# One-core expert layer: deeper gather queue, ScalarE eviction with scores, dense product moved behind the expert loop

**Profile.** The page is one execution under the profiler, slowest core; times in us unless marked ns, Lnnn a source line. Parts: engine busy times, 40 slices in busy tenths (PEclk is TensorE's granted clock), DMA queues, the critical chain, the costliest instruction groups (busy, mean ns, idle before and its releaser), DMA issues.

```text
span 242.2 us, 4074 instructions
## 1 busy us (share of the span) xinstructions
PE 184.5 (76%) x1153; PEld 135.3 (56%) x1153; DVE 169.6 (70%) x502; ACT 89.0 (37%) x293; POOL 140.1 (58%) x144
## 2 busy tenths in 40 slices
PE   7777468898997799997999999999899999000000
PEld 7665356787876477664566656666586767000000
DVE  6967996599975777756697794826657565981663
ACT  2378442569642433531351432523433332000000
POOL 2447444489988676777875848786874532260000
PEclk9979755899997999999999999999999999655555
DMA  5999999996003487779799796998998759945996
GB/s 188 300 265 304 301 358 382 365 344 156 1 1 108 122 223 195 165 181 239 193 276 243 202 263 162 273 264 214 272 239 223 208 83 250 347 140 124 317 380 242
DMA packets 51741, 55.19 MB, mean 228 GB/s; under 512 B 5700, under 2 KB 50694, under 8 KB 51720
## 3 DMA queue, kind: packets, MB, share of 16 engines
q1 hardware_dynamic: 43400, 43.40, 55.8%
q0 software_dynamic: 6144, 9.44, 20.8%
q10 hardware_dynamic: 2176, 2.10, 2.5%
HBM read 37.36 MB, written 17.56 MB: 227 GB/s over the span
## 4 chain that ended last, share of the span: by engine, by line
PE 47%; DMA 15%; DVE 10%; POOL 8%; issue 8%; ACT 6%; SPq 4%; DVEq 0%; POOLq 0%; ACTq 0%
PE ps L746 9%; DMA expert_sums<-eo,to_row 8%; PE ps L905 8%; PE ps L950 5%; PE ps L868 4%; PE ps L846 4%; PE ps L834 4%; DMA wT_lo<-expert_sums 4%; SPq L426 4%; PE ps L892 3%; PE ps L807 3%; POOL kv L367 2%; DMA x<-in_L_attn_X_dram 2%; PE ps L815 2%; PE ps L920 1%
## 5 line engine op out<-in xcount | busy, mean ns | idle before, releaser
L565 POOL DMA_INDIRECT expert_sums<-eo,to_row x32 | 54.8, 1713 | 35.0 <-DMA expert_sums<-eo,to_row 11.3
L540 POOL DMA_INDIRECT gx<-token_rows,from_row x32 | 35.0, 1093 | 13.1 <-issue 6.3
L662 ACT ACTIVATE gxT<-ps 128x256 f32<-128x256 f32 x32 | 12.4, 387 | 51.2 <-PE ps L920 50.2
L905 PE MATMUL ps<-gu,gxT 128*64 128x192 f32 x256 | 27.9, 339 | 0.0
L1161 DVE COPY eo<-ps 128x256 f32<-128x256 f32 x32 | 13.5, 422 | 14.0 <-PE ps L950 9.1
L746 PE MATMUL ps<-wT_hi,xT_lo 128*128 128x512 f32 (+1 forms) x64 | 23.0, 359 | 0.0
L746 PE MATMUL ps<-wT_lo,xT_hi 128*128 128x512 f32 (+1 forms) x64 | 22.8, 355 | 0.0
L746 PE MATMUL ps<-wT_hi,xT_hi 128*128 128x512 f32 (+1 forms) x64 | 22.7, 355 | 0.0
L950 PE MATMUL ps<-dn,hidT 96*64 96x256 f32 x128 | 20.9, 405 | 0.0
L905 PEld LDWEIGHTS ps<-gu,gxT 128*64 128x64 f32 x256 | 15.5, 136 | 6.6 <-issue 4.4
L834 PEld LDWEIGHTS ps<-ident,gx 128*128 128x128 f32 x64 | 10.1, 206 | 14.2 <-issue 14.2
(11 more groups left out here) (166 smaller groups left out, 497.6 us busy)
## 6 DMA issues: line engine op xcount, KB each, us to landing
gu<-_L_ffn_gate_up_proj_dram SPq DMA_DIRECT2D x64, 192.0 KB, 3.9
expert_sums<-zeros SPq DMA_DIRECT2D x6, 1408.0 KB, 12.5
dn<-in_L_ffn_down_proj_dram SPq DMA_DIRECT2D x32, 192.0 KB, 3.4
x<-in_L_attn_X_dram SPq DMA_DIRECT2D x4, 512.0 KB, 5.6
token_rows<-q SPq DMA_DIRECT2D x4, 512.0 KB, 4.1
xT_hi<-expert_sums SPq DMA_DIRECT2D x8, 256.0 KB, 5.4
q<-expert_sums SPq DMA_DIRECT2D x8, 256.0 KB, 7.3
xT_lo<-expert_sums SPq DMA_DIRECT2D x8, 256.0 KB, 6.0
```

The source lines that it names most:

```text
L540: pool.indirect_dma_start(gx[:, i % 4, :], None, rows[:, :], bass.IndirectOffsetOnAxis(ap=from_row[:, i:i + 1], axis=0), bounds_check=T - ...
L565: pool.indirect_dma_start(sums[:, :], bass.IndirectOffsetOnAxis(ap=to_row[:, i:i + 1], axis=0), eo[:, i % 4, :], None, bounds_check=2 * SU ...
L662: act.activation(gxT[:, i % 2, :, :], ps[:, B_GXT, 0:D].rearrange("p (k c) -> p k c", k=KD), ACT.Copy).then_inc(gxT_ok, 1)
L905: mm = pe.matmul(ps[CAP * e:CAP * e + CAP, B_H, 0:2 * I], gxT[:, i % 2, kd, CAP * e:CAP * e + CAP], gu[:, i % NW, e, kd, :], start=(kd == ...
```

**Timings so far.**

| what | before |
|---|---|
| median of the runs | 242.97 us |
| the profiled execution, its own time | 244.01 us |
| its span in the profile | 242.2 us |
| PE busy | 184.5 us (76%) |
| DVE busy | 169.6 us (70%) |
| ACT busy | 89.0 us (37%) |
| POOL busy | 140.1 us (58%) |
| first and last issue of a scatter | 85.6 and 213.9 us |
| from a scatter's issue to its landing, min / median / max | 2.6 / 5.9 / 14.1 us |
| DMA busy share, 170 to 190 us | 0.92 (245 GB/s) |
| DMA busy share, 215 to 225 us | 0.40 (94 GB/s) |

**Reference program.**

```python
xn = layernorm(x)
Q, K, V = split(xn @ W_in.T + b_in)             # 256 each
Q, K = rope(Q, 128), rope(K, 128)
A = sum over the sequence of (K / |K|) * V
attn = (A * Q) @ W_out.T + b_out + xn
scores = softmax(xn @ gate_w.T); w, e = top_k(scores, 6)
for each expert e:                               # 64 experts, 64 places each
    gx = xn[tokens of e]
    g, u = split(gx @ gate_up_proj[e])           # 256 -> 2 x 96
    routed[tokens of e] += (silu(g) * u) @ down_proj[e] * w
shared = (silu(xn @ shared_gate_w.T) * (xn @ shared_up_w.T)) @ shared_down_w.T
out = x + attn + routed + shared
```

**Patch.**

- A ring of eight gather buffers instead of four; the four added rows lie in the memory of `scores` and `expo`, and gathers run seven passes ahead. The waits ahead of a gather are dropped, and the bounds checks of gather and scatter are too.
- The scores are applied by ScalarE when it copies an expert pair's output out of PSUM (two instructions of 64 rows each); VectorE's `take_scores` and `output` are gone.
- A QKV projection in the loop is cut into its Q and K part and its V part, in two passes.
- A group of the shared expert is spread over five passes instead of four.
- The dense product of all 16 tiles and the last two down products of the shared expert stand behind the loop.
- Each of the four tables of sums has its own memory when it is read back (the first no longer lies on `q`). The loads are issued by SP and, for the last table, by ACT; GpSimd adds the first two tables to each other.

```diff
--- before.py
+++ after.py
...
-SCALE_AT = (4, 8)
+SCALE_AT = (2, 4)
+GX = 8
+AHEAD = 7
 PART = 2
 RING = 6
...
-FILL = [[] for _ in range(NP)]
+FILL = [[] for _ in range(NP + 3)]
...
-    _at += 1
-FILL[_at + SCALE_AT[0]] += [("scale", 0)]
-FILL[_at + SCALE_AT[1]] += [("scale", 1)]
+    FILL[_at] += [("qk", _t)]
+    FILL[_at + 1] += [("v", _t)]
+    _at += 2
+for _s in range(2):
+    FILL[_at + SCALE_AT[_s]] += [("scale", _s)]
 for _g in range(NG):
     for _b in range(3):
-        FILL[_at + 4 * _g + _b] += [("up", _g, _b)]
-    FILL[_at + 4 * _g + 3] += [("hid", _g)]
-    FILL[_at + 4 * _g + 4] += [("split", _g)]
-    _i = _at + 4 * _g + (6 if _g < NG - 1 else 5)
-    FILL[_i] += [("down", 2 * _g)]
-    FILL[_i + 1] += [("down", 2 * _g + 1)]
-_at += 4 * NG + 2
+        FILL[_at + 5 * _g + _b] += [("up", _g, _b)]
+    FILL[_at + 5 * _g + 3] += [("hid", _g)]
+    FILL[_at + 5 * _g + 5] += [("split", _g)]
+    _late = 7 if _g == NG - 1 else 8
+    FILL[min(_at + 5 * _g + _late, NP)] += [("down", 2 * _g)]
+    FILL[min(_at + 5 * _g + _late + 1, NP)] += [("down", 2 * _g + 1)]
 for _t in range(NT):
     FILL[_t] += [("rotq", _t)]
-    FILL[_at + _t * (NP - _at) // NT] += [("qt", _t)]
 
 
...
-        sum_at = ((q[:, 0:SEQ_TILES, :], q[:, SEQ_TILES:NT, :]),
-                  tuple(xT_hi[:, h, :].bitcast(F32).rearrange("p (n d) -> p n d", d=D) for h in range(2)),
+        sum_at = (tuple(xT_hi[:, h, :].bitcast(F32).rearrange("p (n d) -> p n d", d=D) for h in range(2)),
+                  (w_raw[:, 0:SEQ_TILES, :], kv[:, 0:SEQ_TILES, :]),
                   tuple(xT_lo[:, h, :].bitcast(F32).rearrange("p (n d) -> p n d", d=D) for h in range(2)),
                   tuple(w[:, :, :].bitcast(F32).rearrange("p k c -> p (k c)")[:, 0:SEQ_TILES * D]
                         .rearrange("p (n d) -> p n d", d=D) for w in (wT_hi, wT_lo)))
+        spare_rows = ((gx, 4), (scores.rearrange("p n e -> p (n e)")[:, 0:3 * ROW].rearrange("p (r c) -> p r c", c=ROW), 3),
+                      (expo.rearrange("p a b e -> p (a b e)")[:, 0:ROW].rearrange("p (r c) -> p r c", c=ROW), 1))
+        gx_row = [a[:, r, :] for a, n in spare_rows for r in range(n)]
         xn = q
         bias = gx[:, :, :].rearrange("p r c -> p (r c)")[:, 0:QKV + D]
...
+            sp.wait_ge(shup_ok, 3 * NG)
+            sp.wait_ge(a_ok, NT)
             sp.wait_ge(scattered[0], 16 * chain.count(0))
-            sp.wait_ge(shup_ok, 3 * NG)
             for n in range(NT // PART):
-                load_sum(1, n)
-            sp.wait_ge(qt_ok, NT)
-            for n in range(NT // PART):
-                load_sum(0, n)
+                load_sum(sp, 0, n)
+                load_sum(sp, 1, n)
             sp.wait_ge(scattered[1], 16 * chain.count(1))
             for n in range(NT // PART):
-                load_sum(2, n)
-                load_sum(3, n)
+                load_sum(sp, 2, n)
             sp.wait_ge(out_done, 16 * NT // PART)
...
             def gather(i):
-                if i >= 4:
-                    pool.wait_ge(gtr_ok, i - 3)
-                    pool.wait_ge(wsl_ok, 2 * (i - 3))
-                pool.indirect_dma_start(gx[:, i % 4, :], None, rows[:, :],
-                                        bass.IndirectOffsetOnAxis(ap=from_row[:, i:i + 1], axis=0),
-                                        bounds_check=T - 1, oob_is_err=False).then_inc(gx_in[i % 4], 16)
+                pool.indirect_dma_start(gx_row[i % GX], None, rows[:, :],
+                                        bass.IndirectOffsetOnAxis(ap=from_row[:, i:i + 1], axis=0)).then_inc(gx_in[i % GX], 16)
 
             pool.wait_ge(index_ok, 1)
...
-                if i + 6 < NP:
-                    gather(i + 6)
+                if i + AHEAD < NP:
+                    gather(i + AHEAD)
                 for f in FILL[i - 1] if i else []:
-                    if f[0] == "qkv":
+                    if f[0] == "v":
                         inverse_norms(f[1], 1)
                 pool.wait_ge(eo_ok, i + 1)
                 if place[i]:
                     pool.wait_ge(scattered[chain[i]], 16 * place[i])
                 pool.indirect_dma_start(sums[:, :], bass.IndirectOffsetOnAxis(ap=to_row[:, i:i + 1], axis=0),
-                                        eo[:, i % 4, :], None, bounds_check=2 * SUMROWS - 1, oob_is_err=True,
-                                        compute_op=ALU.add).then_inc(scattered[chain[i]], 16)
+                                        eo[:, i % 4, :], None, compute_op=ALU.add).then_inc(scattered[chain[i]], 16)
+            for n in range(NT // PART):
+                pool.wait_ge(sum_in[0][n], 16)
+                pool.wait_ge(sum_in[1][n], 16)
+                pool.tensor_tensor(sum_part(1, n), sum_part(1, n), sum_part(0, n), ALU.add).then_inc(half_sum, 1)
             for c in range(2):
                 pool.wait_ge(scattered[c], 16 * chain.count(c))
...
+            def output(i):
+                act.wait_ge(down_ok, i + 1)
+                if i >= 4:
+                    act.wait_ge(scattered[chain[i - 4]], 16 * (place[i - 4] + 1))
+                for e in range(2):
+                    s = slice(CAP * e, CAP * e + CAP)
+                    w = gx_row[i % GX][s, D + 2 * i + e:D + 2 * i + e + 1]
+                    out_e = act.activation(eo[s, i % 4, :], ps[s, B_EO[i % 2], 0:D], ACT.Identity, scale=w)
+                out_e.then_inc(eo_ok, 1)
+
...
+                    if f[0] == "v":
                         qkv_copy(f[1])
                     elif f[0] == "hid":
...
+                output(i)
+            for t in range(NT):
+                q_high(t)
+            act.wait_ge(shup_ok, 3 * NG)
+            act.wait_ge(scattered[1], 16 * chain.count(1))
+            for n in range(NT // PART):
+                load_sum(act, 3, n)
             for n in range(NT // PART):
...
-                    mms += [(a[:, kd, P * t:P * t + P], b[:, kd, cols])
-                            for kd in range(KD) for a, b in passes(xT_hi, xT_lo, wT_hi, wT_lo)]
-                    for m, (a, b) in enumerate(mms):
-                        mm = pe.matmul(o, a, b, start=(m == 0), stop=(m == len(mms) - 1))
-                mm.then_inc(qkv_ok, 1)
+                project_part(t, 0)
+
+            def project_v(t):
+                if t:
+                    pe.wait_ge(v_copied, t)
+                project_part(t, 1).then_inc(qkv_ok, 1)
+
...
             def gx_transposes(i):
-                pe.wait_ge(gx_in[i % 4], 16 * (i // 4 + 1))
...
+                    if f[0] == "qk":
+                        project_qk(f[1])
+                    elif f[0] == "v":
+                        project_v(f[1])
...
-                for t in qts[1:]:
-                    q_transposes(t)
-                for t in qts:
-                    if t:
-                        dense(t - 1)
-                if i == NP - 1:
-                    dense(NT - 1)
                 pe.wait_ge(hidT_ok, i + 1)
                 pe.wait_ge(dn_in[i % NW], 16 * (i // NW + 1))
...
+            for f in FILL[NP]:
+                shared_down(f[1])
+            for t in range(NT):
+                q_transposes(t)
+                if t:
+                    dense(t - 1)
+            dense(NT - 1)
 
 
...
 
-            def take_scores(i):
-                dve.wait_ge(gx_in[i % 4], 16 * (i // 4 + 1))
-                if i >= 4:
-                    dve.wait_ge(hid_ok, i - 3)
-                for e in range(2):
-                    s = slice(CAP * e, CAP * e + CAP)
-                    dve.tensor_copy(wsl[s, i % 4:i % 4 + 1], gx[s, i % 4, D + 2 * i + e:D + 2 * i + e + 1]).then_inc(wsl_ok, 1)
-
             def hidden(i):
 
                 dve.wait_ge(sg_ok, i + 1)
-                dve.wait_ge(wsl_ok, 2 * i + 2)
                 if i:
                     dve.wait_ge(ht_ok, i)
-                dve.scalar_tensor_tensor(out=hid[:, :], in0=sg[:, :], scalar=wsl[:, i % 4:i % 4 + 1],
-                                         in1=ps[:, B_H, I:2 * I], op0=ALU.mult, op1=ALU.mult).then_inc(hid_ok, 1)
-
-            def output(i):
-                dve.wait_ge(down_ok, i + 1)
-                if i >= 4:
-                    dve.wait_ge(scattered[chain[i - 4]], 16 * (place[i - 4] + 1))
-                dve.tensor_copy(eo[:, i % 4, :], ps[:, B_EO[i % 2], 0:D]).then_inc(eo_ok, 1)
+                dve.tensor_tensor(hid[:, :], sg[:, :], ps[:, B_H, I:2 * I], ALU.mult).then_inc(hid_ok, 1)
...
+            def add_shared(t2):
+                xx = x[:, 2 * t2:2 * t2 + 2, :]
+                dve.wait_ge(shd_ok, t2 + 1)
+                dve.wait_ge(resid_ok, NG)
+                dve.tensor_tensor(xx, ps[:, B_SHD, :].rearrange("p (n d) -> p n d", n=2), xx,
+                                  ALU.add).then_inc(shadd_ok, 1)
+
...
                                           sh_hi[0:SI - P, 1, :].bitcast(F32), ALU.subtract).then_inc(shlo_ok, 1)
-                for t in qts[1:]:
-                    q_low(t)
-                    if t >= 2:
-                        add_dense(t - 2)
```

(101 more changed lines are left out.)

1 line of the change is left out of this document (removed).

**Effect.** Change in run time: -2.8%.

The changed kernel takes 237.78 us (median of four runs, 234.56 to 239.04) against 244.01 us of the kernel before on the same chip: 0.9718 of its time, 95% interval 0.9659 to 0.9777. It is 6.2 us faster, and outside the range that was forecast. The ratio is taken from fast runs alone, without the slow one of 239.04 us, and so is not the quotient of the two medians.

What follows compares the result with a forecast made beforehand. TensorE, then a transfer chain, was taken as the bound, GpSimd as the next. Scatter path: last scatter 205 us, tables to 219, addition and store to 223; VectorE's path: 224 plus store. Forecast 225 us, between 214 and 235.

Steps and rivals of the forecast that it cites:

- The pace of the loop: In the loop, GpSimd as next bound: 3.26 us a pass, 1.89 without a gather; scatter of pass 29 near 186 us.
- the dense product's removal: Last passes of the loop: dense product with transposes, about 1 us a tile, taken out; loop ends about 16 us sooner.
- When the dense product begins: Behind the loop: the moved dense product runs beside the closing scatters, from about 187 to 207 us.
- What stands behind the dense product: On VectorE: 24 additions of 0.69 us, 17 us, ending at 224 us, plus the store.
- the other path: Behind the last scatter: last two tables read in about 15 us, to 219, addition and store 4 us: 223 us.
- The scatters and the last tables: At the end: last scatter lands near 205 us; issuing from two engines cuts the tables' reading from 18.2 to about 15 us.
- The strongest way to the other side: ScalarE's output waits for the scatter four passes back; loop still ends near 198 us, the rest follows in series: 245 us.

**Why the prediction was wrong.**

**The outcome and its main cause.** The kernel became 6.2 us faster (244.0 to 237.8 us) and not the 18 us that were forecast. The dense product, moved behind the loop, began 11 us later than forecast and ended at 217.9 us and not near 207, and VectorE's 24 additions and the store stand behind it in series, to 236.1 us. So the time that the new schedule takes out of the loop comes back behind it. With the whole old schedule put back, and VectorE adding the first two tables itself, the changed kernel took 235.99 us (ratio 0.9692, interval 0.9637 to 0.9747), no more than with the new schedule (0.9718, 0.9659 to 0.9777). In the traces of these two the stretch from the first scatter to that of pass 29 is 8.7 us shorter with the new schedule (100.8 against 109.5), and the stretch from there to the end 9.2 us longer (48.8 against 39.6). These two kernels differ in who adds the first two tables, too. With GpSimd adding in both, the old schedule took 240.8 us and the new one was 3 us better; in the traces GpSimd's additions hold VectorE's up only in the old one. The new schedule with VectorE adding was not run.

**The pace of the loop: near in number, by luck, and not by the mechanism that was forecast.** The forecast held GpSimd for the next bound, at 3.26 us a pass and 1.89 without a gather, and put the scatter of pass 29 near 186 us. It came at 187.3 us. GpSimd's own work set the pace only to about 127 us: up to there the chain of work that ended last runs through GpSimd, and from 137 to 180 us through TensorE alone. From 140 to 180 us TensorE was busy without a gap (20.00 of 20.00 us from 150 to 170), and the passes without a gather took 3.0 us each and not 1.89, with GpSimd waiting for earlier scatters. The forecast's sum also takes all 32 passes, 25 with a gather and seven without, where 25 and four come before the scatter of pass 29; with its own terms that is 180 us and not 186. A count too high and a pace too fast met near the measured number. TensorE's last pass ended at 190.7 us, 7.6 us sooner than before, where the dense product's removal alone was to bring some 16: in the loop TensorE was busy 11.2 us less (98.2 against 109.5) and idle 2.8 us more (6.0 against 3.2, most of it waiting for VectorE's hidden values). Why its work fell by 11 us and not 16 stays open.

**When the dense product begins: wrong, and this is the step that failed.** The forecast had it run beside the closing scatters from about 187 to 207 us. It ran from 198.05 to 217.9 us. Its length, 20 us, was right; its start was 11 us late. Of these, 3.7 us are the end of the last pass, at 190.7 us. The other 7.4 us were put at nothing: the change itself moves the last two down products of the shared expert behind the loop, they stand ahead of the dense product in TensorE's order, and they wait for ScalarE's split of the last group. They ended at 198 us, at the lower clock in part (the granted clock was 0.66 on the mean from 190 to 205 us, 1.00 before). With these two products put among the tiles of the dense product, which then began at 192 us, the kernel took 234.3 us, 3.5 us less. With the shared expert back in four passes a group, so that they fell into the loop, it took 234.8 us; there the loop was 3.4 us longer and the stretch behind it 6.3 us shorter. So spreading the shared expert costs more than it brings as long as its last products stand ahead of the dense product.

**What stands behind the dense product: right in size, but the forecast's own sum leaves the store out.** VectorE's 24 additions were put at 17 us; they ran from 218.4 to 233.3 us, 14.9 us. In the forecast they ended at 224 us "plus the store", and the other path, scatter and table loads, at 223 us with the store. The total of 225 us has no store on the longer path (2.8 us here), nor the 1.8 us by which the device time exceeds the span (237.87 against 236.1 us, 244.01 against 242.2 before). With both it would have said 228 to 229 us. With the dense product 11 us late, 207 + 11 + 15 + 3 for the store gives 236, the span that was measured, and 1.8 more the time.

**The scatters and the last tables: beside the point.** The last scatter landed near 205.9 us, where the forecast had 205. The two last tables were not read from two engines at once as forecast: the loads of the fourth were issued only from 216.1 us, behind ScalarE's copies for the dense product. Still VectorE waited for no table behind 218 us. With the fourth table's loads issued 12 us sooner the kernel took 238.6 us, no difference that can be measured.

**The strongest way to the other side: it did not happen.** ScalarE's output was to wait for a scatter four passes back and hold the loop at 198 us. In the loop and its tail it waited 4.1 us for a scatter, in two passes, and 31.9 us for TensorE's product, and the stretch from the first scatter to that of pass 29 shortened by 13 us.

**What the lasting gain is made of.** In the kernel before, gathers waited for a free buffer in the passes with QKV (0.86 us idle ahead of one), and scatters came every 5.0 us there. With the ring of eight alone in the kernel before, they came every 4.45 us, the loop was 3.3 us shorter and the time 2 us less (0.9918, 0.9876 to 0.9961). That is a part of the gain of 3% that the old schedule kept with VectorE's own additions and everything else of the change in place. What else may bring the rest: the scores and copies in ScalarE, the dropped bounds checks (a gather took 1.02 us on the mean and not 1.09) and the tables' own memory and second queue (from pass 29 to the end 39.6 us against 42.7). These were not tried one by one, and their shares stay open.

**What to carry to other kernels.**

Work that is taken out of a loop and put behind it is saved only where something else there takes as long and runs beside it: add up, in each engine's own order, all that has to come before and after it, also what the same change puts there. When one bound is lifted, check the next one pass by pass: an intermediate number that comes out right does not show that the engine held for the bound is the bound. A forecast that lets two paths end at almost the same time has no slack, and any lateness of one of them goes straight to the end. Before an engine is given another's elementwise work, see what the other one does meanwhile and what they share.

**What the runs showed of the hardware.**

GpSimd's additions of two SBUF tensors keep VectorE's additions of two SBUF tensors out. Placed among the tiles of the dense product while GpSimd was adding, one VectorE addition took 7.92 us where its like took 0.68, and ended 0.55 us after GpSimd had finished all of its additions; with the old schedule four of them took 10.76 us against 2.48. With the additions of GpSimd taken out, none was over 0.69 us, and that kernel took 4.8 us less (240.8 to 236.0), in part because VectorE also need not wait any longer for GpSimd's sums to begin. In the changed kernel itself nothing of this is seen, because VectorE's additions come after GpSimd's end at 212.0 us; the dense product's lateness hid it. VectorE's instructions with one operand in PSUM ran at their usual 0.42 us while GpSimd was adding (201.5 to 212.0 us):

```profile
203.64 0.42 DVE L1170 TENSOR_TENSOR qT_lo<-ps,qT_hi 128x256 fp32r<-128x256 f32 x1 [0.42 <-ACT qT_hi L675]
203.99 0.41 DVE L1176 TENSOR_TENSOR x<-ps,x 128x256 f32<-128x256 f32 x1
```

The Trainium skill, page "SBUF — State Buffer", section "SBUF: two separate sides", has this as an exclusive lock: VectorE with two SBUF inputs and a GpSimd instruction that reads SBUF share a pair of ports, and whichever starts first holds it for its whole instruction. The traces agree on who blocks whom, and add that the wait is not for one instruction: GpSimd's additions began 1.24 us apart (four in 5.5 us), and VectorE got in between none of them.
